# Moving an attention layer's first operand loads and last operand stores across a stage boundary, and all key stores to SyncE's queue

### What does this kernel compute?

```python
def reference(...):
    xn = _layernorm(x)
    qkv = (xn @ W_qkv + b_qkv).reshape(B, T, 3, H, Dh).transpose(2, 0, 3, 1, 4)
    q, k, v = (qkv[0], qkv[1], qkv[2])
    q = q * cos + rotate_half(q) * sin
    k = k * cos + rotate_half(k) * sin
    attn = softmax(einsum('bhqd,bhkd->bhqk', q, k) * scale)
    out = einsum('bhqk,bhkd->bhqd', attn, v)
    ...
    weights, idx = _gate(xn, w_gate)          # grouped top-4 of 16 experts
    routed = einsum('tef,ehf,te->th', silu(xn @ w1_e) * (xn @ w3_e), w2_e, combine)
    return x + (out @ W_out + b_out) + routed + shared
```

### What was edited?

SyncE issues the key stores too, ScalarE none. The loads of the first group move from the step that stored three batches to step 16 of 32, behind a wait for the first batch's stores. The two halves of the last batch are stored by SyncE's program of stage_b, after the loads of the second group, one half on each side of the first rows of maxima; the wait for all operand stores moves behind them, ahead of the load of the experts' weights.

```diff
-            def store_parts(k, t, b):
-                if isinstance(k, int) and k == NT - BACK + 1:
+            def first_loads(k, t, b):
+                if k == 2 * TPB:
                     for i in range(2):
-                        sp.wait_ge(st_out[i], STORES * 16 * (B - 1))
-                        sp.wait_ge(v_out[i], TPB // 2 * 16 * (B - 1))
+                        sp.wait_ge(st_out[i], STORES * 16)
+                        sp.wait_ge(v_out[i], TPB // 2 * 16)
                     load_operands(sp, s_q, s_k, first["qt"], first["kt"][0], 0, first["qk_in"], first["late_in"])
                     load_values(sp, s_v, first["vt"], 0, 0, first["v_in"])
...
+            def store_parts(k, t, b):
+                if t % 4 == 3 and k < NT - TPB:
+                    sp.wait_ge(p1_ok, k + 1)
+                    sp.wait_ge(p2_ok, k + 1)
+                    store_half(sp, s_q, s_k, stg, b, t // 4, st_out[t // 4])
+
+            for k in range(NT + BACK):
+                for lag, part in ((0, store_xn), (PROJ, store_v), (0, first_loads), (BACK, store_parts)):
+                    if 0 <= k - lag < NT:
+                        part(k - lag, (k - lag) % TPB, (k - lag) // TPB)
...
-            steps(act, B, TPB, NT, [(0, root), (0, normalise), (BACK + 1, store_keys), (BACK, part1), (TURN, turn),
-                                    (PROJ, take)])
+            steps(act, B, TPB, NT, [(0, root), (0, normalise), (BACK, part1), (TURN, turn), (PROJ, take)])
...
+def store_half(eng, s_q, s_k, stg, b, hh, done):
+
+    for part in range(PARTS):
+        for blk in range(4):
+            heads = slice((blk % 2) * H // 2, (blk % 2 + 1) * H // 2)
+            if blk < 2:
+                dst = s_q[hh, b:b + 1, part, :, heads, :]
+            else:
+                dst = s_k[b:b + 1, part, :, heads, hh * QH:(hh + 1) * QH]
+            eng.dma_start(dst.rearrange("b d h t -> (b h) d t"), stg[:, hh, part, blk, :].bitcast(F32))\
+                .then_inc(done, 16)
...
             load(1, 1)
             load_v(1, 0, 1)
+            store_half(sp, s_q, s_k, first["stg"], B - 1, 0, first["st_out"][0])
+            rows(FIRST_ROWS, 0, 0)
+            store_half(sp, s_q, s_k, first["stg"], B - 1, 1, first["st_out"][1])
             for i in range(2):
-                sp.wait_ge(first["st_out"][i], STORES * 16 * B)
                 sp.wait_ge(first["v_out"][i], 16 * NT // 2)
             for i in range(4):
                 sp.wait_ge(first["xn_out"][i], 16 * NT // 4)
-            rows(FIRST_ROWS, 0, 0)
...
                 if g == 0:
+                    for i in range(2):
+                        sp.wait_ge(first["st_out"][i], STORES * 16 * B)
                     sp.wait_ge(eid_ok, 1)
```

More of the change, by code:

```diff
@@ L174, in stage_a @@
         p1_ok, p2_ok = sem("p1_ok"), sem("p2_ok")
+        first["stg"] = stg
         st_out, v_out, xn_out = first["st_out"], first["v_out"], first["xn_out"]
```

### Where does the old version spend its time?

The page is one execution under the profiler, slowest core; times in us unless marked ns, Lnnn a source line. Parts: engine busy times, 40 slices in busy tenths (PEclk is TensorE's granted clock), DMA queues, the critical chain, the costliest instruction groups (busy, mean ns, idle before and its releaser), DMA issues. The chain is left out here.

```text
span 1393.5 us, 27712 instructions
## 1 busy us (share of the span) xinstructions
PE 1268.4 (91%) x6717; PEld 649.0 (47%) x6718; DVE 1034.8 (74%) x1653; ACT 750.8 (54%) x1616; POOL 538.4 (39%) x829
## 2 busy tenths in 40 slices
PE   5978755897899999999999999999899999989998
PEld 2434322333333333333333333333588888856665
DVE  6458676785788888888888888888555555537777
ACT  4534320575677777777777777777533333322221
POOL 6756652446532231313222231321176766740000
PEclk9988975697999999999999999999999999989999
DMA  5344355065431333223331332222455555547774
GB/s 187 117 128 137 124 154 140 9 208 172 131 74 55 95 88 78 65 68 96 80 79 51 91 94 73 75 57 73 126 159 158 158 158 155 160 159 218 241 240 127
DMA packets 126755, 169.25 MB, mean 121 GB/s; under 512 B 50109, under 2 KB 98653, under 8 KB 124702
## 3 DMA queue, kind: packets, MB, share of 16 engines
q1 hardware_dynamic: 107006, 118.40, 30.2%
q0 software_dynamic: 15360, 42.04, 9.3%
q10 hardware_dynamic: 4352, 8.39, 2.0%
HBM read 96.58 MB, written 71.64 MB: 121 GB/s over the span
## 5 line engine op out<-in xcount | busy, mean ns | idle before, releaser
L981 DVE TENSOR_REDUCE mx<-pm 128x1 f32<-128x1024 f32 x532 | 626.4, 1218 | 99.9 <-PE pm L1050 99.3
L956 ACT ACTIVATE pr<-pst 128x512 f32<-128x512 f32 x1024 | 530.3, 603 | 213.4 <-PE pst L1074 212.5
L1074 PE MATMUL pst<-qt,kt 50*128 50x512 f32 x1024 | 405.8, 472 | 2.7 <-ACT pr L956 1.1
L1050 PE MATMUL pm<-kt,qt 48*128 48x512 f32 x1064 | 363.9, 453 | 19.8 <-DVE mx L981 15.1
L1050 PEld LDWEIGHTS pm<-kt,qt 48*128 48x128 f32 x1064 | 169.9, 194 | 271.9 <-DVE mx L981 241.0
L1084 PE MATMUL po<-pr,vt 128*17 128x512 f32 x2048 | 276.2, 612 | 0.7 <-ACT pr L956 0.7
L1074 PEld LDWEIGHTS pst<-qt,kt 50*128 50x128 f32 x1024 | 175.4, 188 | 86.7 <-ACT pr L956 78.0
L1219 POOL DMA_INDIRECT s_y<-ys_c,slot_c x144 | 140.1, 973 | 79.1 <-issue 55.2
L874 POOL CAST mp<-mx 128x16 fp32r<-128x16 f32 x33 | 6.5, 198 | 422.1 <-DVE mx L981 422.1
L1282 PE MATMUL c_pG<-w13s,xt_c 128*128 x576 | 150.3, 384 | 0.1
L896 POOL DMA_INDIRECT s_xg<-p_rows,p_slot x128 | 124.9, 975 | 56.5 <-issue 30.2
(11 more groups left out here) (198 smaller groups left out, 1339.3 us busy)
## 6 DMA issues: line engine op xcount, KB each, us to landing
xg<-s_xg SPq DMA_DIRECT2D x144, 128.5 KB
yg<-s_y SPq DMA_DIRECT2D x32, 512.0 KB, 4.1
kt<-s_k SPq DMA_DIRECT2D x34, 256.0 KB
qt<-s_q SPq DMA_DIRECT2D x68, 128.0 KB
s_k<-stg ACTq DMA_DIRECT2D x32, 256.0 KB
s_q<-stg SPq DMA_DIRECT2D x32, 256.0 KB
vt<-s_v SPq DMA_DIRECT2D x17, 272.0 KB, 11.6
w13s<-w SPq DMA_DIRECT2D x1, 4608.0 KB
```

The source lines that it names most:

```text
L956: nc.scalar.activation(pr[:, (k % 2) * 4 + ORDER[i], :], pst[bank(gg, k, i)][:, :], ACT.Exp, scale=SCALE).then_inc(exp_ok, 1)
L981: nc.vector.tensor_reduce(mx[:, half, col:col + 1], pm[slot][:, :, :].rearrange("p a n -> p (a n)"), AX.X, ALU.max).then_inc(mx_free, 1)
L1050: mm = pe.matmul(pm[slot][:, kk, :], qt[buf][rows, half, pair, qi * P:(qi + 1) * P], kt[buf][rows, pair, kk * 512:(kk + 1) * 512], start=T ...
L1074: pe.matmul(pst[bank(buf, k, i)][:, :], kt[buf][rows, pair, kc * P:(kc + 1) * P], qt[buf][rows, half, pair, :], start=True, stop=True)\
```

### How long did it take before?

| what | value |
|---|---|
| median of three runs | 1390.12 us (1390.03 to 1390.65) |
| the profiled execution: its own time, its span | 1396.34 us, 1393.5 us |
| busy: PE, DVE, ACT, POOL | 91%, 74%, 54%, 39% |
| stretch 145 to 190 us (projections): PE, DVE, ACT, POOL busy | 35.74, 32.80, 17.03, 31.62 us of 45 |
| stretch 190 to 212 us (their end): PE, DVE, ACT, POOL busy | 4.27, 16.16, 3.32, 5.97 us of 22 |
| SyncE's issues of a half's queries begin at | 73.62, 96.01, 120.91, 143.63, 167.96 us |
| SyncE's five issues of small stores after those of 143.63 us | 1.80, 1.79, 1.41, 1.28, 0.87 us (0.33 us when nothing is queued) |
| waits of ScalarE for the values' store, 20 to 250 us | 4.1 us in all, 2 times |

### Did it help?

Faster: a run takes 1.1% less time than it did.

The changed kernel takes 1376.65 us (median of four runs, 1373.64 to 1377.63) against 1390.07 us before: a ratio of 0.989, with a 95% interval of 0.9869 to 0.9911, so 13.4 us faster. That lies at the lower edge of the range; the size of the forecast was 5 us. The profiled executions have spans of 1374.9 and 1393.5 us; the one of before was itself some 6 us above its median, so a difference of two traces can be a few us larger than that of the medians.

A forecast was written before the change was run, and what follows sets the result against it. The prediction took the projections and their handover to the attention, held up by store issues on ScalarE and SyncE, as the place of gain. It summed -7.7 - 4 + 6 to about -6 us: 1385 us, between 1376 and 1395.

The forecast's parts named there:

- All three signs: Projections and handover: tail stores removed -7.7 us, ScalarE freed of key stores -4 us, loads before a half's stores +6 us.
- ScalarE's relief: Projections: ScalarE no longer issues key stores, but stalls for value buffers behind SyncE's eight stores; -4 us over six halves.
- the two ranges behind the -4 us: Projections, ScalarE's stall per half: 4 to 6 us after the change instead of about 5 to 6 us before.
- The tail: End of projections: without SyncE's last stores the attention starts soon after VectorE's end, -7.7 us.
- Nothing lost inside the attention: Attention: SyncE's stores end before the first maxima rows are wanted, 26 us after its start; no cost expected.
- The loads' new place, in the middle of the projections: Projections: loads once hidden in the tail stand directly before a half's stores; of 8 to 10 us, about +6 us felt.
- The strongest other way, SyncE's queue as the limit of the projections: Projections: 16 issues per half, 23 us, plus 10 us of loads; ScalarE stalls 2 us longer per half; 1404 us; slower 0.22.

### Why was the prediction right or wrong?

The main cause: ScalarE, whose copies feed TensorE, no longer stops for 5 to 6 us in each half batch (four tiles) to issue key stores, at every second half after a wait for VectorE. With the last batch's stores moved but ScalarE still issuing the other keys, the kernel took 1381.78 us; with SyncE issuing them, 1362.67 us, 19.1 us less. The new place of the loads, which fetch the attention's first operands, then gives 14.0 us of it back (1376.65 us), and taking the last batch out of the tail brings 7.7 us (1389.44 to 1381.78). These are steps along one chain of kernels, so -7.7 - 19.1 + 14.0 = -12.8 us has to come near the measured -13.4 us; the 0.6 us between them is the difference of the kernel before in two sets of runs (1389.44 and 1390.07 us).

The forecast was -7.7 - 4 + 6 us. All three signs held; two sizes failed, and most of all that of ScalarE's relief. Their errors, -15.1 and +8.0 us, partly cancel, so it is luck that the measured time lies as near to the forecast as it does. (The forecast's sum gives 1384 us where 1385 us was forecast, and the middles of the two ranges behind the -4 us give -3 us.)

- **The tail, forecast -7.7 us: right.** The forecast was that the attention would start right behind VectorE's routing, once SyncE had no stores left there. The gap from the last projected tile to the attention fell by 7.8 us, and moving the last batch's stores alone brought 7.7 us.
- **Nothing lost inside the attention: right.** The maxima rows leave 26.4 us after its start (26.5 before).
- **ScalarE's relief, forecast -4 us: the step that failed, mis-sized, measured -19.1 us with the loads late and -8.6 us with them early.** The forecast set 4 to 6 us of new stall per half, from the store of the values behind eight stores, against 5 to 6 us of old stall. Both sides were wrong. The eight stores take 9.1 us on SyncE alone, not 11.6: the 1.45 us per store was read where ScalarE issued four stores at the same time, and from a SyncE program that still had its loop (written out, and beside ScalarE's four, SyncE's four took 4.75 to 5.33 us instead of 5.58 to 6.34 us). What then reaches ScalarE, with the loads late, is 3.7 to 3.9 us at three of six halves, and it is caught up: the copies of queries and keys around the first such wait stand at 57.12, 63.24 and 65.74 us, so two steps of 4.2 us took 8.6 us together. The old stall was larger than the issue: with only the last batch's stores moved, ScalarE stood 45.4 us in six halves while its own issues took 5 to 6 us each, the rest being a wait for VectorE ahead of the issue at every second half. Putting the key stores one step later in ScalarE's program, which spares it that wait, gained 2.5 us (1379.28 us), or 5.3 us with each taken against the kernel before that was measured with it, and left 14.2 us of TensorE's 23.9 us of waits for ScalarE's copy; so the larger part is the issuing with what follows from it, though the split is not measured closely, as ScalarE's waits for a value buffer rose from 2.7 to 10.9 us. With the keys on SyncE TensorE's waits for ScalarE's copy, 23.9 us, were gone, and its waits for VectorE grew from 4.0 to 15.3 us.
- **The loads' new place, in the middle of the projections, forecast +6 us: right in direction, mis-sized, measured +14.0 us with the keys on SyncE.** The forecast took the time of issuing them, 8 to 10 us, less some slack. Issuing took 7.2 us, but the small store behind them waited 7.56 us more for its own issue, and the next half's eight stores followed at once. ScalarE waited 9.18 and 8.66 us for a value buffer, and the projections fell 11.8 us behind within two tiles: TensorE stood still for 5.44 and 3.85 us, and after each of these a tile's matmuls of queries and keys took 3.78 us instead of 1.98 us (granted clock 0.54 from 105.5 to 112.5 us, 1.00 before). In the old place the same 15 us lie under VectorE's routing: with the loads alone put back there, the kernel took 1362.67 us.
- **The strongest other way, SyncE's queue as the limit of the projections (1404 us), did not come.** Sixteen issues in a half would have taken 23 us at 1.45 us each; the measured 9.1 us for eight stores, and small stores that soon return to 0.33 us, leave the queue free for a part of each half.

The Trainium skill, page "DMA: Bandwidth & Descriptors", section "Issuing engines are not separate DMA queues", says that issuing DMAs from several engines at once saves only the sequencer's time for starting them, usually small next to the transfer. The trace fits the first half: eight stores take 9.1 us of one engine, where two engines with four each take about 5 to 6. It shows a case against the second: a half's eight stores, 2.1 MB, were issued in 9.1 us, and the DMA engines took about 12.4 us (46.6 to 59.0 us) to move as much (156 GB/s up to 55.7 us, 217 GB/s after it); and ScalarE's four issues took 5.0 to 6.6 us at each of six halves, and freeing ScalarE of them was worth 19.1 us.

Early loads cost 14.0 us with the keys on SyncE and only 3.5 us (1385.24 against 1381.78 us, intervals that overlap) with the keys on ScalarE. In the traces the loads set the projections back almost equally at first, by 11.8 and 10.9 us at the 19th copy of queries and keys. With the keys on ScalarE, 7.6 us of it is regained by the 21st, where the kernel with late loads itself stands for its key issue (12.8 us for one step, against 7.2 us). With the keys on SyncE the lag is 14.3 us at the 21st and 7.3 us at the 22nd, where the kernel with late loads stands for VectorE (11.8 us for one step, against 4.8 us); but the next two steps take 6.0 and 5.9 us with waits of TensorE for VectorE (1.89 and 1.50 us), and the lag is 11.8 us again at the last copy.

What stays open: why VectorE's work falls so that this regained time is lost again, and why the part behind the attention's start took 1166.6 us in the trace with the loads late and the keys on SyncE, and 1169.7 us in that of the change.

### What carries over to other kernels?

Price a DMA issue by whose program it stands in: here four issues, 5 to 6 us at each of six halves in the engine that feeds TensorE, cost 19.1 us together with the waits ahead of them, while 9 us of SyncE are paid only as far as a buffer runs out behind them. To place a burst of loads, look for the stretch where nobody waits for that queue's next DMA, not for the earliest moment at which the data are there. When a change bundles three moves, price each alone: here one of them hid half of what the others gained.

### What did the runs show of the hardware?

The time of an issue does not tell how long a queue is held. Thirteen loads of some 1.8 MB were issued in 7.2 us, and the next DMA's own issue, a store of 128 KB, then took 7.56 us; it ended when the DMA engines had moved about 1.8 MB since the first load. The same was seen at the attention's start (7.91 us for two stores behind thirteen loads). A stretch of idling slowed what came after it: behind a wait of 5.44 us TensorE's granted clock was 0.54 and a tile's four matmuls took 3.78 us instead of 1.98 us. Stores of 256 KB did not cost a fixed time either: the first two of eight took 1.45 us together, the fifth and sixth 3.20 us.
